# Moving the last two residual adds of the output stage from VectorE to GpSimd

### Which function is being tuned?

```python
xn = _layernorm(x)
# state-space block: projections, convolution, gate, scan over the tokens -> y
out = einsum('blh,dh->bld', y, W_out) + b_out
attn = _layernorm(xn + out, ln_g, ln_b)
# experts: each token goes to two of eight
h = mod(int(xn[:, 0] + xn[:, 1]), 8);  sel = [h, (h + 1) % 8]
ffn = 0.5 * sum(relu(xn @ W1[e] + b1[e]) @ W2[e] + b2[e] for e in sel)
return x + attn + ffn
```

### What was edited?

GpSimd, once it has issued its last gather, waits for the gathers and the x of pieces 6 and 7 and makes the two adds `GA[n] + XB[n]`. VectorE's `add_x(6)` and `add_x(7)` are gone from its order. Where VectorE adds pieces 6 and 7 into the output it waits on a semaphore of GpSimd's adds; pieces 0 to 5 stay as they were.

```diff
+        s_xp = sem("x_added_to_last_outputs")
+        NXP = 2
...
                                                  compute_op=ALU.bypass).then_inc(s_gat[n], 16)
+            for n in range(NB8 - NXP, NB8):
+                pool.wait_ge(s_gat[n], 16 * TB8)
+                pool.wait_ge(s_xg[n], 16)
+                nc.gpsimd.tensor_tensor(GA[n], GA[n], XB[n], ALU.add).then_inc(s_xp, 1)
...
             def add_base(n):
                 dve.wait_ge(s_fg, sum(len(by_scalar(m)) > 0 for m in range(n + 1)))
                 dve.wait_ge(s_fp, scaled(2 * n + 1)[1])
-                dve.wait_ge(s_xb, n + 1)
+                if n < NB8 - NXP:
+                    dve.wait_ge(s_xb, n + 1)
+                else:
+                    dve.wait_ge(s_xp, n - (NB8 - NXP) + 1)
                 V.tensor_tensor(VV[n], VV[n], GA[n], ALU.add).then_inc(s_fo, 1)
...
             scale_gain(11)
-            add_x(6)
             gain(5)
...
             add_base(6)
-            add_x(7)
             scale_batch(6)
...
                 if h == 1:
                     dve.wait_ge(s_fp, len(VG))
-                    dve.wait_ge(s_xb, NB8)
+                    dve.wait_ge(s_xp, NXP)
```

### What does the profiler show before the change?

The page is one execution under the profiler, slowest core; times in us unless marked ns, Lnnn a source line. Parts: engine busy times, 40 slices in busy tenths (PEclk is TensorE's granted clock), DMA queues, the critical chain, the costliest instruction groups (busy, mean ns, idle before and its releaser), DMA issues. The chain is left out here.

```text
span 474.7 us, 11677 instructions
## 1 busy us (share of the span) xinstructions
PE 419.2 (88%) x3387; PEld 369.6 (78%) x3387; DVE 393.9 (83%) x666; ACT 315.9 (67%) x898; POOL 241.4 (51%) x272
## 2 busy tenths in 40 slices
PE   1047999998998899999999999899998999799991
PEld 1035788886998899999999999799997555478881
DVE  6989676775649999999999999899981459994997
ACT  2686799998776667777665567465666666426873
POOL 4595777777423223333263244643321777776730
PEclk9999999999899989999999999999999999989997
DMA  9997334523121121212231234422112818188544
GB/s 235 260 412 265 103 116 131 164 81 107 52 55 33 33 44 33 44 39 46 65 67 35 42 92 122 101 67 50 39 40 44 223 49 225 52 230 225 161 128 133
DMA packets 111417, 52.78 MB, mean 111 GB/s; under 512 B 48880, under 2 KB 106392, under 8 KB 111384
## 3 DMA queue, kind: packets, MB, share of 16 engines
q1 hardware_dynamic: 106328, 43.48, 35.2%
q0 software_dynamic: 4096, 8.40, 5.8%
q10 hardware_dynamic: 960, 0.52, 0.4%
HBM read 28.12 MB, written 24.25 MB: 110 GB/s over the span
## 5 line engine op out<-in xcount | busy, mean ns | idle before, releaser
L1444 PE MATMUL PS<-AR 128*128 128x128 f32 x1184 | 140.4, 277 | 4.2 <-ACT AR L766 4.2
L1444 PEld LDWEIGHTS PS<-AR 128*128 128x128 f32 x1184 | 137.1, 194 | 5.0 <-ACT AR L766 5.0
L766 ACT ACTIVATE AR<-PS,VC 128x256 f32<-128x256 f32 x296 | 112.2, 489 | 4.7 <-PE PS L1432 4.0
L1430 PE MATMUL PS<-XT,RR 128*128 128x256 f32 x296 | 86.5, 292 | 3.6 <-POOL XT L579 3.4
L1431 PE MATMUL PS<-XT,RR 128*128 128x256 f32 x296 | 83.3, 281 | 0.0
L1432 PE MATMUL PS<-XT,RR 128*128 128x256 f32 x296 | 83.3, 281 | 0.0
L579 POOL TENSOR_TENSOR XT<-XTF,XT 128x256 fp32r<-128x256 f32 x35 | 33.9, 969 | 91.4 <-ACT XT L743 91.4
L573 POOL DMA_INDIRECT sorted_tokens<-RA,posi x64 | 62.2, 971 | 23.7 <-DMA sorted_tokens<-RA,posi 11.3
L603 POOL TENSOR_TENSOR AR<-AR,b2p 128x256 f32 x37 | 36.1, 975 | 56.2 <-ACT AR L779 53.2
L779 ACT ACTIVATE AR<-PS 128x128 f32 x74 | 16.4, 274 | 68.6 <-PE PS L1444 66.2
L1430 PEld LDWEIGHTS PS<-XT,RR 128*128 128x128 f32 x296 | 56.3, 190 | 5.1 <-POOL XT L579 4.7
(11 more groups left out here) (230 smaller groups left out, 859.5 us busy)
## 6 DMA issues: line engine op xcount, KB each, us to landing
sorted_tokens<-AR SPq DMA_DIRECT2D x10, 512.0 KB, 5.7
XSIN<-sorted_tokens SPq DMA_DIRECT2D x160, 32.0 KB
sorted_outputs<-AR SPq DMA_DIRECT2D x37, 128.0 KB, 1.9
RA<-in_L_attn_x_dram SPq DMA_DIRECT2D x8, 512.0 KB, 8.1
normalised_tokens<-RA SPq DMA_DIRECT2D x16, 256.0 KB
RB<-normalised_tokens SPq DMA_DIRECT2D x8, 512.0 KB, 6.9
AR<-in_L_ffn_W_dram SPq DMA_DIRECT2D x15, 256.0 KB, 3.2
out_dram<-RB SPq DMA_DIRECT2D x7, 512.0 KB, 3.3
```

The costliest lines, as they stand in the source:

```text
L766: nc.scalar.activation(HID[n][:, k, :], ps[2 * n + k // 2][:, (k % 2) * FT:(k % 2 + 1) * FT], ACT.Relu, bias=B1C[:, e, k:k + 1]).then_inc( ...
L1430: T.matmul(bank, W1h[slot][:, w], XT[:, 0:FT], start=True, stop=False)
L1444: ins = T.matmul(ps[5 + h][:, 0:D], HID[n][:, k, h * P:(h + 1) * P], W2S[slot][:, k, :], start=(n == 0 and k == 0), stop=(n == 1 and k == ...
```

### What were the times without the change?

| | before |
|---|---|
| median of three runs | 476.51 us (476.04 to 476.83) |
| profiled execution, its own time | 476.49 us |
| span of the profile | 474.7 us |
| TensorE busy | 419.2 us (88%) |
| VectorE (DVE) busy | 393.9 us (83%) |
| ScalarE (ACT) busy | 315.9 us (67%) |
| GpSimd (POOL) busy | 241.4 us (51%) |
| chain that ended last, by engine | DVE 1%, issue 0% |

### What happened to the run time?

Slower: a run takes 0.53% more time than it did.

The kernel became slower: the median of 22 runs is 478.20 us, against 475.92 us for 22 runs of the kernel before taken beside them (the three runs told of above are among these). The ratio is 1.0053, with a 95% interval of 1.0034 to 1.0071; on 475.92 us that is 2.5 us, from 1.6 to 3.4 (the two medians lie 2.3 us apart).

A forecast was written before the change was run, and what follows sets the result against it. The prediction took VectorE, almost without a gap from 434 us, to bound the kernel's end. From 476.5 us it took 2.3 for the freed adds and added 4.1 for VectorE's stops: 478.3 us, range 475.2 to 479.6.

The forecast's parts named there:

- What the change frees: VectorE's row from 434 us to the end: two adds of 128x1024 removed free about 2.3 us, alone giving 474.2 us.
- What the change costs: Output stage from 455.6 us: two GpSimd adds of 2.35 us stop VectorE up to 4.7 us, taken as 4.1.
- The semaphore: Output stage: GpSimd's sums ready by about 461 us, VectorE asks at about 464.6 and 467.7, so nobody is held up.
- The sum: Whole kernel: 476.5 - 2.3 + 4.1 = 478.3 us; slower given 0.70.
- the main price: Output stage: VectorE adds with both inputs in SBUF wait until GpSimd's add is over, 4.1 us charged.
- The other side: Output stage: adds fall mostly beside PSUM readers and in VectorE's small gaps, loss under 1 us, kernel 475.0; faster 0.17.

### Why was the prediction right in its time, and where its terms were off?

**The main cause.** The kernel is slower because GpSimd's add and VectorE's two-input instructions on SBUF exclude each other, so that two adds of 128x1024 on GpSimd stop VectorE for 4.30 us, while they spare it 2.27 us. VectorE sets the end in this stage, and the last stretch of its work, from its add of x to piece 5 to its last add, grew from 17.48 to 19.49 us. With GpSimd's two adds alone put into the kernel before, for no use, the stretch grew by 4.29 us; with GpSimd filling a tile in place of adding it did not grow (17.47 us). Nor is every instruction of VectorE stopped: eight scalings with one input in PSUM took 2.16 us beside a GpSimd add, as without it. The Trainium skill, SBUF — State Buffer, section "Who interferes with whom", says that a VectorE instruction with two SBUF inputs contends with a GpSimd instruction that reads SBUF, and not with one that only writes it. These runs agree on both halves: 4.29 us for the adds, nothing for the fills.

**What the change frees.** The prediction took 2.3 us off for the two adds, and held that if that were all the kernel would take 474.2 us, since VectorE works almost without a gap to the end and the chain that ended last lies on it. As a statement on the adds' removal by itself this step was mis-sized. With the adds taken away from both engines the stretch shrank by 1.5 us only, to 15.96: VectorE, sooner by an add, then waits 0.7 us for ScalarE, which follows TensorE. (The kernel's time, 2.1 us less, from 0.8 to 3.4, is too coarse to tell.) The profile before had it: the chain that ended last is followed back there only to 464.08 us, behind the first of the two adds at 459.68, and ScalarE's next result was ready only 0.43 us ahead of its use. In the changed kernel itself the 2.27 us do count in full, because VectorE has been stopped twice before it comes to that place, and then finds ScalarE's results ready.

**What the change costs.** The prediction estimated 2.35 us for an add of GpSimd from its two-input instructions of 256 and 512 columns (0.75 and 1.28 us), and charged 4.1 us for two, 4.7 less a part that would fall beside instructions that read PSUM. An add that began in the clear did take 2.35 us, where the second add was held back until VectorE read PSUM. But in the changed kernel neither add fell beside such an instruction: the first hit the gain of piece 4 (3.38 us in place of 1.22), the second a product of 8 columns (2.31 in place of 0.17). Each stopped VectorE for 2.15 us, 4.30 in all. So the charge was 0.2 us low, and its account of what lowers the 4.7 was wrong: nothing fell beside reads of PSUM, and an add of 2.35 us cost VectorE 0.2 less than its length, for a reason that no run shows. The Trainium skill, GPSIMD Engine Reference, section "Key points", puts VectorE at about twice the speed in elementwise work; the trace agrees, with 1.22 us against 2.35.

**The semaphore.** That nobody would wait for GpSimd's sums was right: both were there by 460.77 us, and VectorE first needs one at 468.43 us.

**The sum.** Forecast were 478.3 us, 1.8 above the 476.5 of the three runs before; measured were 478.20 against 475.92, a ratio of 1.0053 (1.0034 to 1.0071) or some 2.5 us, and 2.01 us in the traced stretch. That the forecast came within 0.1 us is in part luck: its base lay 0.6 us above the median of the 22 runs, and its charge 0.2 us below what was lost. What carried the sign was the main price, read from the old trace: a product of VectorE of 32 columns that began just ahead of a GpSimd instruction with two inputs in SBUF took 0.19 us, and the next one, begun within it, 0.60.

**The other side.** The prediction named as the strongest way to a faster kernel that the adds fall mostly beside PSUM readers. The mechanism exists, but not in this order of work. With the second add held back until VectorE scaled eight tiles out of PSUM, its price fell from 2.14 to 0.10 us, and the stretch was 17.43 us, that of the kernel before (ratio 1.0005, 0.9975 to 1.0034). With both adds placed so, the most to be had would be what the removal gives, 1.5 us by the stretch; that was not tried.

### What carries over to other kernels?

An add moved from VectorE to GpSimd cost VectorE nearly the whole length of the GpSimd instruction, as VectorE had two-input instructions on SBUF to run beside it: 2.15 us of stop, of an add of 2.35, for 1.14 us of work saved, though GpSimd was idle and the result early. So look at what VectorE does in the very microseconds in which GpSimd would run: work that only writes, or work beside VectorE's reads of PSUM, was nearly free. And ask what waits next once VectorE is relieved: with the two adds merely left out, VectorE waited for ScalarE and TensorE, and its stretch shrank by 1.5 of the 2.3 us.

### What did the runs show of the hardware?

- A stopped instruction shows no idle time ahead of it: the wait lies inside its own duration, so VectorE looked busier (18.92 us against 16.91 in the stretch) with two instructions fewer. A product of 8 columns that lasts 2.31 us is the mark.
- The engines took turns. VectorE's instructions stood back to back, and yet GpSimd's waiting add came in when the current one ended: its second add, waiting from 457.67, ended at 460.77, and with the 2.35 us of an add in the clear it ran from about 458.4 (an estimate), where VectorE's gain was ending (458.57). GpSimd had waited longer there than VectorE's next instruction, so whether it is turns or order of arrival stays open.
- A VectorE instruction with one tensor in PSUM and one in SBUF (and a column of scale factors in SBUF) went on at full speed beside GpSimd's add: 2.16 us for eight, as without it.
- Nor was a VectorE instruction with a single input in SBUF stopped. In the expert stage before the change, a transpose of 128x256 lay within a GpSimd add and took 0.45 us, as it mostly does (median 0.445 of 42):

```profile
264.80 0.73 POOL L603 TENSOR_TENSOR AR<-AR,b2p 128x256 f32 x1 [2.23 <-ACT AR L779]
264.94 0.45 DVE L979 STREAM_TRANSPOSE XTF<-XSIN 128x256 f32<-128x256 f32 x1
```

- A GpSimd instruction with a single input in SBUF waits as well: in the expert stage before the change one of 128x128 that took 0.30 us in four of its eight runs took 0.92 beside a pair of VectorE products with two inputs in SBUF. It began at 305.56 us and ended at 306.48, and the products ended at 306.36.
